# A graph network kernel: the catch-up of the first sums is laid over fifteen slots instead of nine

## The chip, the cores and the metric

The kernel runs on one core of a Trainium2 chip. The metric is the device time of one execution in microseconds; of the kernel before there are three timed runs and one profiled run. Times inside the run are given from the start of the profiled span.

## What is computed

The reference is four graph layers over 3,125 nodes with 64 features and 103,125 edges that are sorted by target node. Each layer takes h = relu(layernorm(x)) and adds a result to x:

```python
x = x + segment_sum(exp(-edge_weight)[:, None] * h[dst], src)          # layer 0
x = x + relu((segment_sum(h[src], dst) / max(deg, 1)) @ W + b)         # layer 1
x = x + mlp2(concat([h, segment_sum(edge_attr, src)]))                 # layer 2
x = x + mlp3(concat([h, mean of msg(h[dst], edge_attr) over src]))     # layer 3
```

Only two sums matter here, that of layer 0 and that of `edge_attr` in layer 2. The kernel computes both in one stage, `scatter_and_sum`, together with counts of edges between nodes that later layers use.

## The kernel before

`scatter_and_sum` does two things side by side, which `in_stream` interleaves in a fixed order on every engine.

The first is the stream of 75 blocks of 11 x 125 edges. For a block, ScalarE (ACT) copies the edge attributes into a row buffer (L700), TensorE (PE) turns them (L961) and projects them and works out the rank of each row (L969 to L978), VectorE (DVE) puts the projection into the row buffer (L788) and the places of the rows into `posbuf` (L794), and GpSimd (POOL) then sends the block to `sorted_rows` in DRAM with eleven indirect DMAs (L677). There are three row buffers, so ACT's copy for block b waits until POOL's DMAs of block b-3 have landed. With the fourth DMA of a block POOL also reports the block before it as landed.

The second is the sums: 25 rounds (one for each tile of 125 target nodes) of 13 steps. A step takes one pair of windows of 224 sorted rows. DVE makes the one-hots (L1148), ACT weighs and copies them (L739, L741), PE builds a matrix and counts (L1027, L1031), ACT copies the matrix (L724), and PE multiplies it with h and sums the attributes (L1012, L1015); two steps later DVE takes the counts (L909), three steps later it adds the sums (L921). The windows come in two batches for a round, one of seven pairs and one of six, with 14 and 12 window DMAs on the queue of SyncE (SP, L664). A batch is loaded when the blocks that it needs have landed and when PE has freed the same batch of the round before. Round d needs blocks 0 to 3d+3.

The order: the first nine blocks (0 to 8) go without any sums. Then nine blocks (9 to 17) carry the list `CATCH_UP`, 52 steps, which are rounds 0 to 3. Then a loop of nine turns, two rounds and six blocks in each, with 4, 4 and 5 steps to three blocks, does rounds 4 to 21 beside blocks 18 to 71; round 22 runs beside blocks 72 to 74, and rounds 23 and 24 (26 steps) come after the last block. A "slot" below is one block's share of this order: the parts of the block are placed after the slot's first steps, and what makes `posbuf` comes after its fourth step on DVE. What follows the stage (three dense layers, the sums of layer 1, the messages of layer 3) begins when it has ended.

```python
    for k, n in enumerate(CATCH_UP):
        with_steps(SUB + k // SUB, k % SUB, [(tile_at(x // NG), x % NG) for x in range(done, done + n)])
        done += n
    with engine.Fori(3, 12) as mm:
        three(mm * 2, Tile(mm * 2 - 2, mm - 1, 0))
```

Of the kernel before, what the change touches and what calls it, by code (L numbers as in the profile page):

```python
# [63 lines left out]
RING = 5  # L64
HELD = 10
SIX = 6
CATCH_UP = (6, 6, 6, 6, 6, 6, 6, 5, 5)

Tile = namedtuple("Tile", "d half odd")

# [377 lines left out]
def in_stream(engine, stages, beside, open_batch, step, close):  # L448

    slots = (range(0, 4), range(4, 8), range(8, NG))
    openings = [s0 for s0, _ in BATCHES]

    def block(m, i):

        return m * SUB + i, i, m

    def one_step(t, s):  # L460
        if s in openings:
            open_batch(t, openings.index(s))
        step(t, s)

    def with_steps(m, i, steps):
        stages[0](*block(m, i))
        for k, (t, s) in enumerate(steps):
            one_step(t, s)
            if k + 1 < len(stages):
                stages[k + 1](*block(m, i))  # L470

    def three(m, t):
        for i in range(SUB):
            with_steps(m, i, [(t, s) for s in slots[i]])

    for m in range(SUB):
        for i in range(SUB):
            for stage in stages:
                stage(*block(m, i))
            beside(m * SUB + i)  # L480
    done = 0
    for k, n in enumerate(CATCH_UP):
        with_steps(SUB + k // SUB, k % SUB, [(tile_at(x // NG), x % NG) for x in range(done, done + n)])
        done += n
    with engine.Fori(3, 12) as mm:
        three(mm * 2, Tile(mm * 2 - 2, mm - 1, 0))
        three(mm * 2 + 1, Tile(mm * 2 - 1, mm - 1, 1))
    three(NT - 1, tile_at(NT - 3))
    for d in (NT - 2, NT - 1):
        for s in range(NG):  # L490
            one_step(tile_at(d), s)
    close()


def tile_at(d):
    return Tile(d, d // 2, d % 2)
# [31 lines left out]
def scatter_and_sum(nc, g):  # L528
# [9 lines left out]
    with ExitStack() as ctx:  # L538
# [67 lines left out]
        with nc.Block() as block:  # L606
            @block.sync
            def _(sp):
# [41 lines left out]
                def open_batch(t, f):  # L650
# [11 lines left out]
                    for i in range(2 * (s1 - s0)):  # L662
# [3 lines left out]
                                     ).then_inc(filled[f], 16)  # L666

                in_stream(sp, [load], beside, open_batch, nothing, nothing)
                sp.wait_ge(g["weights_in"], 16 * 13)

# [23 lines left out]
            def _(act):  # L694
# [39 lines left out]
                def step(t, s):  # L734
# [17 lines left out]
                    if i == 3 and not (isinstance(t.d, int) and t.d == 0 and f == 0):  # L752
                        store_counts(*((t, 0) if f else (before(t, 0, 1)[0], 1)))

                in_stream(act, [prepare, empty_turned], beside, nothing, step,
                          lambda: [copy_matrix(tile_at(NT - 1), NG - 1), store_counts(tile_at(NT - 1), 1)])
                for i in range(2):
# [3 lines left out]
            def _(dve):  # L761
# [169 lines left out]
                def step(t, s):  # L931
# [7 lines left out]
                    if before(t, s, 3):  # L939
                        flush(*before(t, s, 3))  # L940

                rank(0, 0)
                end = tile_at(NT - 1)
                in_stream(dve, [nothing, prepare, rank_next, nothing, project], beside, open_batch, step,
                          lambda: [count(end, NG - 2), flush(end, NG - 3), count(end, NG - 1), flush(end, NG - 2), flush(end, NG - 1)])
                dve.wait_ge(counted, NG * NT)
# [1169 lines left out]
```

## Time and profile before

| what | us |
|---|---|
| median of three runs | 1987.02 (1985.37 to 1999.68) |
| profiled execution | 1985.34 |
| its span, first to last instruction | 1983.7 |
| POOL busy / PE busy in the span | 1111.1 / 1642.6 |
| mean granted TensorE clock | 0.878 of full speed |

1.6 us of the profiled execution lie outside the span. The stage of interest has its blocks on POOL from 63 to 1352 us. Full speed of TensorE is 2.4 GHz; a granted clock of 0.5 is the level of 1.2 GHz.

### The profile page before, as it was taken

The page shows a single profiled execution, that of the slowest core. Times are in us where ns is not written, and L with a number is a line of the kernel's source. Part 1 is how long each engine was busy: PE and PEld are TensorE (multiplying, and loading weights), DVE is VectorE, ACT ScalarE, POOL GpSimd, SP SyncE. Part 2 cuts the span into 40 slices and gives each one's busy share as a digit, 9 for nine tenths or more (in the row PEclk, how much of TensorE's full clock was granted, in tenths as well). Part 3 has the DMA queues.
Part 4 walks back from the last instruction along what each step waited for, and adds up shares of the span by engine and source line. Part 5 has one row for each costly group of instructions (what it writes and reads, how often), then busy time and mean ns, then how long its engine had stood idle before and what let it go on. Part 6 is the DMA issues. An engine that isn't in the chain of part 4 may idle for free. (4 is left out here: it accounts for less than half of the span.)

```text
span 1983.7 us, 57288 instructions
## 1 busy us (share of the span) xinstructions
PE 1642.6 (83%) x17793; PEld 1353.1 (68%) x17793; DVE 1261.3 (64%) x4369; ACT 1066.3 (54%) x2696; POOL 1111.1 (56%) x1006
## 2 busy tenths in 40 slices
PE   3783899988788888788888788879798689999996
PEld 0672677777677777676767677767496467777774
DVE  7445566756565656565556565656734678899884
ACT  0110677766566666666666666657401146666662
POOL 0577777787778787877788787872000022222220
PEclk8555799989899889898989999999896679999997
DMA  9125544544444444444445444443470089999993
GB/s 96 46 56 115 135 135 128 159 129 129 124 124 130 127 126 125 127 124 130 130 130 131 130 131 130 131 115 108 190 267 19 16 230 261 266 273 275 276 269 90
DMA packets 300954, 289.28 MB, mean 146 GB/s; under 512 B 114801, under 2 KB 253294, under 8 KB 300605
## 3 DMA queue, kind: packets, MB, share of 16 engines
q1 hardware_dynamic: 203311, 157.06, 31.2%
q0 software_dynamic: 73200, 68.11, 14.1%
q10 hardware_dynamic: 24221, 61.31, 10.3%
q8 instruction: 121, 1.98, 0.4%
q14 instruction: 101, 0.82, 0.1%
HBM read 206.00 MB, written 79.40 MB: 144 GB/s over the span
## 5 line engine op out<-in xcount | busy, mean ns | idle before, releaser
L677 POOL DMA_INDIRECT sorted_rows<-rowbuf,posbuf x825 | 1013.4, 1228 | 338.3 <-issue 301.6
L739 ACT ACTIVATE weighted<-one_hots,window 112x125 f32<-112x125 bf16 x1300 | 421.9, 399 | 202.2 <-DVE one_hots L1148 200.6
L1027 PE MATMUL ps_mat<-by_src,weighted 112*125 112x125 f32 x2600 | 384.2, 293 | 130.1 <-ACT by_src L741 122.4
L1027 PEld LDWEIGHTS ps_mat<-by_src,weighted 112*125 112x125 f32 x2600 | 332.0, 200 | 171.6 <-issue 88.9
L1697 POOL DMA_DIRECT2D window<-sorted_rows x150 | 82.6, 550 | 426.2 <-issue 226.6
L1671 ACT ACTIVATE by_src<-src_hot 112x500 f32<-112x500 bf16 x325 | 216.8, 674 | 136.1 <-PE ps_msg_t L1647 97.2
L909 DVE TENSOR_SCALAR_CACHE_REDUCE counts<-ps_mat 128x125 bf16<-128x125 f32 x650 | 161.1, 286 | 175.5 <-ACT mat L724 175.0
L1148 DVE TENSOR_TENSOR one_hots<-iota,keys_now 112x1000 bf16<-112x1000 f16 x325 | 219.5, 675 | 0.4
L741 ACT ACTIVATE by_src<-one_hots 112x500 f32<-112x500 bf16 x325 | 211.2, 650 | 0.0
L1647 PE MATMUL ps_msg_t<-by_src,msg 112*64 112x125 f32 x2600 | 211.2, 283 | 0.0
L1015 PE MATMUL ps_sums<-by_src,window 112*64 112x125 f32 x2600 | 206.2, 276 | 0.0
L1031 PE MATMUL ps_mat<-one_hots 112*128 112x125 bf16 x1300 | 202.4, 290 | 0.0
L724 ACT ACTIVATE mat<-ps_mat 125x250 f32<-125x250 f32 x325 | 119.2, 367 | 138.9 <-PE ps_mat L1031 138.4
L1634 PE MATMUL ps_p<-h_parts,turned 125*128 125x64 bf16 (+1 forms) x3900 | 179.5, 195 | 13.7 <-DVE turned L1606 13.6
L1634 PEld LDWEIGHTS ps_p<-h_parts,turned 125*128 125x128 bf16 x3900 | 140.0, 99 | 68.9 <-issue 40.0
L788 DVE TENSOR_SCALAR rowbuf<-ps_x 125x384 f32<-125x384 f32 (+1 forms) x150 | 78.0, 520 | 159.2 <-PE ps_x L978 157.2
L921 DVE TENSOR_TENSOR agg<-agg,ps_sums 128x375 f32<-128x375 f32 x300 | 162.4, 541 | 0.0
L1015 PEld LDWEIGHTS ps_sums<-by_src,window 112*64 112x64 f32 x2600 | 159.9, 140 | 0.0
L1614 DVE TENSOR_TENSOR msg<-ps_p,window 112x256 f32<-112x256 f32 x325 | 136.3, 420 | 32.5 <-DMA window<-sorted_rows 28.1
L969 PE MATMUL ps_x<-w1a_bot_twice,ea_t 128*125 128x128 f32 x900 | 141.9, 304 | 16.1 <-ACT ea_t L709 16.1
L1012 PE MATMUL ps_sums<-mat,h_now 125*64 125x125 f32 x1300 | 150.5, 303 | 0.0
L969 PEld LDWEIGHTS ps_x<-w1a_bot_twice,ea_t 128*125 128x125 f32 x900 | 121.1, 204 | 41.3 <-ACT ea_t L709 20.1
(271 smaller groups left out, 2114.3 us busy)
## 6 DMA issues: line engine op xcount, KB each, us to landing
window<-sorted_rows SPq DMA_DIRECT2D x650, 86.6 KB
window<-sorted_rows SPq DMA_DIRECT2D x500, 85.3 KB, 5.8
key_row<-key_rows ACTq DMA_DIRECT2D x77, 336.0 KB, 7.1
ea<-in_edge_attr_dram SPq DMA_DIRECT2D x75, 308.0 KB
count_ring<-counts SPq DMA_DIRECT2D x25, 832.0 KB, 6.8
sorted_rows<-rowbuf,posbuf POOLq DMA_INDIRECT x825
window<-sorted_rows POOLq DMA_DIRECT2D x150, 85.3 KB, 6.0
key_row<-key_rows ACTq DMA_DIRECT2D x26, 448.0 KB, 7.1
```

The lines of the kernel that those rows point to most:

```text
L677: nc.gpsimd.indirect_dma_start(g["rows"], bass.IndirectOffsetOnAxis(ap=posbuf[j][:, t:t + 1], axis=0), rowbuf[j][:, t, :], None).then_inc( ...
L739: nc.scalar.activation(weighted[0:PW, r, e, :], hot[:, r, OF_DST, 0:NP, e], ACT.Copy, scale=window[:, f, i, e // 2, e % 2, EA_W + M_W:EA_W ...
L741: nc.scalar.activation(by_src[:, r, :, :], hot[:, r, OF_SRC, 0:NP, :].rearrange("p c e -> p e c"), ACT.Copy).then_inc(weighed, 1)
L921: nc.vector.tensor_tensor(sums, sums, out[:, 0:3 * NP], ALU.add).then_inc(flushed, 1)
L969: nc.tensor.matmul(ps_x[0:EP, a // 3, a % 3 * 128:a % 3 * 128 + w], ea_t[0:w, a, 0:EP], wa2[0:w, 0:w], start=True, stop=True)
L1015: last = nc.tensor.matmul(out[j * D:(j + 1) * D, w * NP:(w + 1) * NP], window[:, f, i, w, j, 0:EA_W].bitcast(F32), by_src[:, r, 2 * w + j, ...
L1027: nc.tensor.matmul(ps_mat[slot3(s)][0:NP, 0, w * NP:(w + 1) * NP], weighted[0:PW, r, 2 * w + j, :], by_src[:, r, 2 * w + j, :], start=j == ...
L1031: last = nc.tensor.matmul(ps_mat[slot3(s)][:, 1, w * NP:(w + 1) * NP], hot[:, r, OF_SRC, :, 2 * w + j], hot[:, r, OF_DST, 0:NP, 2 * w + j] ...
L1148: return nc.vector.tensor_tensor(out, g["iota4"][:].unsqueeze(1).to_broadcast([PW, 2, NP, 4]), keys.rearrange("p k w j -> p k (w j)").unsq ...
L1634: last = nc.tensor.matmul(gathered_p(n)[:, 2 * w + j, :], turned[:, seventh(n), 2 * w + j, :], part[:, a * D:(a + 1) * D], start=a == 0, s ...
L1647: last = nc.tensor.matmul(ps_t[half:half + D, 0:NP], msg[:, seventh(n), s, :], by_src[:, seventh(n), s, :], start=n == 0 and s < 2, stop=n ...
L1671: nc.scalar.activation(by_src[:, seventh(n)], src_hot[:, n].rearrange("p c s -> p s c"), ACT.Copy).then_inc(cast, 1)
```

## The change

The list of the catch-up becomes 15 slots with 5, 5, 5, 5, 6 steps three times over: 78 steps, rounds 0 to 5, beside blocks 9 to 23. The loop has one turn less and begins with round 6 and block 24. The numbers of blocks, rounds and steps, and the 26 steps after the last block, stay the same.

```diff
-CATCH_UP = (6, 6, 6, 6, 6, 6, 6, 5, 5)
+CATCH_UP = (5, 5, 5, 5, 6) * 3
...
-    with engine.Fori(3, 12) as mm:
+    with engine.Fori(4, 12) as mm:
         three(mm * 2, Tile(mm * 2 - 2, mm - 1, 0))
         three(mm * 2 + 1, Tile(mm * 2 - 1, mm - 1, 1))
```

## Rows read from the trace of the kernel before

**Rows 1.** The page's first part: busy time, share of the span, instructions.
```profile
PE 1642.6 (83%) x17793; PEld 1353.1 (68%) x17793; DVE 1261.3 (64%) x4369; ACT 1066.3 (54%) x2696; POOL 1111.1 (56%) x1006
```

**Rows 2.** Windows: blocks 9 to 17, then 18 to 73; busy (instructions) of each engine, clock.
```profile
225.00:391.80 166.80, 155.56 (x1519) 131.72 (x1518) 112.95 (x444) 124.21 (x357) 122.98 (x99) 0.98 0.48 131
391.80:1335.70 943.90, 785.72 (x7408) 670.66 (x7404) 559.81 (x2177) 597.77 (x1695) 752.80 (x616) 0.92 0.48 128
```

**Rows 3.** POOL's waits, 225.0 to 391.8: total us, times, longest.
```profile
POOL sorted_rows L677 <- issue: 28.1, 92, 0.3
POOL sorted_rows L677 <- DVE posbuf L794: 15.4, 6, 4.4
```

**Rows 4.** POOL's waits, 391.8 to 1335.6.
```profile
POOL sorted_rows L677 <- issue: 180.0, 590, 0.6
POOL sorted_rows L677 <- DVE posbuf L794: 7.7, 15, 1.5
```

**Rows 5.** POOL in order of time: first DMA of blocks 9, 10, 16, 18, 24.
```profile
225.04 1.19 POOL L677 DMA_INDIRECT sorted_rows<-rowbuf,posbuf  x1 [0.30 <-issue]
...
242.66 1.19 POOL L677 DMA_INDIRECT sorted_rows<-rowbuf,posbuf  x1 [1.36 <-DVE posbuf L794]
...
357.74 1.33 POOL L677 DMA_INDIRECT sorted_rows<-rowbuf,posbuf  x1 [1.77 <-DVE posbuf L794]
...
391.80 1.19 POOL L677 DMA_INDIRECT sorted_rows<-rowbuf,posbuf  x1 [0.30 <-issue]
...
492.59 1.19 POOL L677 DMA_INDIRECT sorted_rows<-rowbuf,posbuf  x1 [0.30 <-issue]
```

**Rows 6.** DVE in order of time: `posbuf` of blocks 9, 16, 17, 18.
```profile
223.70 0.23 DVE L794 SCALAR_TENSOR_TENSOR posbuf<-best,in_order,given_positions 125x11 int32<-125x11 f32 x1
...
356.57 0.23 DVE L794 SCALAR_TENSOR_TENSOR posbuf<-best,in_order,given_positions 125x11 int32<-125x11 f32 x1
...
372.48 0.23 DVE L794 SCALAR_TENSOR_TENSOR posbuf<-best,in_order,given_positions 125x11 int32<-125x11 f32 x1
...
389.26 0.23 DVE L794 SCALAR_TENSOR_TENSOR posbuf<-best,in_order,given_positions 125x11 int32<-125x11 f32 x1
```

**Rows 7.** DVE: first one-hots of the slots of blocks 14, 15, 16, 17.
```profile
303.35 0.67 DVE L1148 TENSOR_TENSOR one_hots<-iota,keys_now 112x1000 bf16<-112x1000 f16 x1
...
320.98 0.67 DVE L1148 TENSOR_TENSOR one_hots<-iota,keys_now 112x1000 bf16<-112x1000 f16 x1
...
343.59 0.67 DVE L1148 TENSOR_TENSOR one_hots<-iota,keys_now 112x1000 bf16<-112x1000 f16 x1
...
358.80 0.67 DVE L1148 TENSOR_TENSOR one_hots<-iota,keys_now 112x1000 bf16<-112x1000 f16 x1
```

**Rows 8.** PE in order of time: two steps' beginnings, a block's projection, the step behind.
```profile
226.66 1.14 PE L1027 MATMUL ps_mat<-by_src,weighted 112*125 112x125 f32 x8
...
228.97 1.14 PE L1027 MATMUL ps_mat<-by_src,weighted 112*125 112x125 f32 x8
...
352.27 1.71 PE L969 MATMUL ps_x<-w1a_bot_twice,ea_t 128*125 128x128 f32 x12
...
354.97 1.06 PE L1027 MATMUL ps_mat<-by_src,weighted 112*125 112x125 f32 x8
```

**Rows 9.** DVE's waits, 225.0 to 391.8.
```profile
DVE keys_now L890 <- DMA window<-sorted_rows: 15.3, 5, 5.2
```

**Rows 10.** SP's queue in order of time: the first batch of round 3.
```profile
323.57 7.88 SPq L664 DMA_DIRECT2D window<-sorted_rows  x14
```

**Rows 11.** Code loading by queue, 225.0 to 391.8, then 492.6 to 1335.7: packets, MB.
```profile
q8 instruction: 13, 0.21, 0.6%
...
q8 instruction: 71, 1.16, 0.6%
```

**Rows 12.** PE behind a round's opening in the loop: two steps in a row.
```profile
530.31 2.01 PE L1027 MATMUL ps_mat<-by_src,weighted 112*125 112x125 f32 x8 [9.33 <-ACT by_src L741]
...
534.55 1.77 PE L1027 MATMUL ps_mat<-by_src,weighted 112*125 112x125 f32 x8
```

## The prediction

> **What bounds the kernel now.** I read the page first, and it misleads: PE is the busiest engine (1642.6 us), POOL has little more than half of the span [rows 1]. But the change lies in one stage, so the windows of that stage come next, cut where POOL begins a block (block 9 at 225.0 us, block 18 at 391.8, block 24 at 492.6) [rows 2, 5]. The reader is to see two regimes there. While the loop runs (blocks 18 to 73), POOL is busy 752.8 of 943.9 us. Its waits name 180.0 us as 590 gaps of "issue", 0.305 us each, which lie between any two indirect DMAs; nobody can be blamed for them, they belong to POOL's own price. Only 7.7 us in 15 waits are for `posbuf`, and 0.3 us of each is the same gap, so 3.2 us in 944 are true idleness [rows 2, 4]. In the loop POOL is the bound: (943.9 - 3.2) / 56 = 16.80 us a block, and PE, at 785.7 us, has slack. In the catch-up (blocks 9 to 17) it is the other way round: PE is busy 155.6 of 166.8 us at a clock of 0.98, and POOL waits 15.4 us in six waits for `posbuf`, that is 15.4 - 6 x 0.3 = 13.6 us of idleness [rows 2, 3]. A block takes 166.8 / 9 = 18.5 us there. Since POOL's 75 blocks are a serial queue from 63 us to 1352 us that everything later follows, an idle microsecond of POOL is a microsecond of the kernel, and these 13.6 us are nearly all there is to win.
>
> **Why POOL waits there.** PE gives the cost of a slot: a step is 228.97 - 226.66 = 2.31 us, the projection of a block 354.97 - 352.27 = 2.70 us [rows 8]. On DVE a slot of six steps takes 320.98 - 303.35 = 17.6 us, and one of five 358.80 - 343.59 = 15.2 us, each with the opening of a round's second batch in it [rows 7]; the difference is PE's step. POOL needs about 17 us for a block. So six steps to a block are slower than POOL, and five are faster. With the waits where a round opens a slot of six steps costs (357.74 - 242.66) / 6 = 19.2 us from block 10 to block 16, and both ends were released by `posbuf` [rows 5].
>
> **The change, part by part.**
>
> (1) Slots of five steps in place of six. From the places of blocks 16, 17 and 18, five steps lie between two `posbuf`s: 372.48 - 356.57 = 15.9 and 389.26 - 372.48 = 16.8, mean 16.35, openings included [rows 6]. For six steps: (356.57 - 223.70) / 7 = 18.98 from block 9 to 16 [rows 6]. The new order has, from `posbuf` of block 9 to that of block 24, twelve intervals of five and three of six: 12 x 16.35 + 3 x 18.98 = 253.1 us on the side of PE, ACT and DVE.
>
> (2) POOL's floor for the same 15 blocks, 9 to 23. In the catch-up a block without idleness is (166.8 - 13.6) / 9 = 17.02 us, in the loop 16.80 [rows 2 to 4]. The difference is in the DMAs themselves, 122.98 / 99 = 1.242 us against 752.80 / 616 = 1.222 [rows 2]. At 17.02 the 15 blocks need 255.3 us. Before they took 492.59 - 225.04 = 267.55 us [rows 5]. So the floor gives 12.3 us, and with 16.80 it would be 15.5.
>
> The Trainium skill has a reason for the longer DMAs (SBUF — State Buffer, "SBUF: two separate sides"): the descriptors of GpSimd's own DMAs can't be written while VectorE holds the port that the two share. By that rule the loss goes with the amount of VectorE's work, which the change moves but doesn't reduce, so the gain would be the whole 13.6 us of idleness and not 12.3. The rows don't say more than that DMAs are 20 ns longer where VectorE is denser.
>
> (3) What lies between floor and outcome. The two sums, 253.1 and 255.3, are almost the same pace, and when block 9 starts POOL has its `posbuf` only 225.04 - 223.93 = 1.1 us ahead, and 0.9 of that passes even where a start waits for it (357.74 against 356.80) [rows 5, 6]. So every slot that is late by more than what the slots before it have gained makes POOL idle again. Slots of six steps are late by 18.98 - 17.02 = 2.0 us, three times; each comes after four of five steps that gain 0.7 each, 2.7 in all. On the mean it just holds. Single openings are worse: the waits in the catch-up before go from 1.4 to 4.4 us [rows 3, 5]. I take 2.5 us for this, from 0 to 7, nearer to the low end because the leads add up over four slots. Gain 12.3 - 2.5 = 9.8 us.
>
> (4) Openings. A batch's 14 window DMAs take SP 7.9 us to issue after PE frees the last pair [rows 10], then the landing, one-hots and weighing; PE has six steps and at least one projection in that time, 6 x 2.31 + 2.7 = 16.6 us [rows 8], and DVE waited 15.3 us in five waits for seven openings [rows 9]. Twelve slots of five steps don't shorten that time, they put 15 blocks' work among 78 steps in place of 9 among 52, so the cover grows a little. But the catch-up now has eleven openings beside blocks 9 to 23, not seven. Its cost is inside the 16.35 and 18.98 above; it is the main rival below.
>
> (5) The gate for landed blocks. Round 4 now opens with the slot of block 19 and needs blocks 0 to 15, round 5 with the fourth step of block 21's slot and needs 0 to 18. POOL reports these with the fourth DMA of blocks 16 and 19, six us after their starts: 225 + 7 x 17 + 6 = 350 us and 401. A slot's first step comes some 14 us ahead of its block's DMAs (343.59 against 357.74) [rows 5, 7], so the steps come at about 381 and 426, and their windows are wanted 12 us sooner, at 369 and 414. No wait; cost nothing. From round 6 on it is the loop as before, in which this gate holds the rounds and POOL hides it.
>
> (6) One turn of the loop becomes straight code. Code loading is 13 packets in 166.8 us in the straight part (0.078 a us) and 71 in 843.1 us in the loop (0.084) [rows 11], so no more is loaded for a step in straight code. Nothing, and hidden by POOL in any case.
>
> (7) The end. After the last block there are 26 steps as before, and POOL's last block ends earlier by the gain; what follows moves as a whole.
>
> **Sum.** 9.8, say 10 us off the profiled execution: 1985.3 - 10 = 1975.3 us. The median of the three runs stands 1.7 us above the profiled one, so on its scale 1977; I name 1976 between the two. A measurement of this kernel can tell about 1%, 20 us, from no change (its three runs spread over 14 us), and the sum is half of that.
>
> **The rivals.**
>
> (a) Nothing is lost between: the leads hold, POOL never waits, and the loop's 16.80 counts: 13.6 to 15.5 us, 1970 to 1973. For it: PE at five steps has 15.2 us against 16.8. Against: the lead of 1.1 us at the start and eleven openings.
>
> (b) The wait for windows takes the place of the wait for PE. From bare slots: 12 x 15.2 + 3 x 17.6 = 235.2 us, and eleven openings at 15.3 / 5 = 3.1 us instead of at the mean of seven make 34, together 269 against 267.5 before: no gain. At 15.3 / 7 = 2.2 it is 259, 8 us better. So this rival ends between 0 and 5 us of gain, 1982 to 1987. For it: one such wait was 5.2 us [rows 9]. Against: both slots of [rows 7] have an opening in them and lost nothing.
>
> (c) Slower: TensorE's clock. In the loop PE stands still for 9.33 us where a round opens, and the steps behind it run at 1.2 GHz, one of them 534.55 - 530.31 = 4.2 us instead of 2.3 [rows 12]; the mean clock is 0.92 there and 0.98 in the catch-up [rows 2]. If PE's thinner work in the new slots lets the clock fall once a slot, each slot gets 1.9 us more. The change turns into a loss when the mean slot exceeds 267.55 / 15 = 17.8 us, and one slow step in each makes it 253.1 / 15 + 1.9 = 18.8, 14 us slower: 2000. Two would be 2028. Against: the 9 us pauses come from the landed gate, which (5) keeps away from these slots, and the slots of five steps in the catch-up had PE busy nearly all the time.
>
> The Trainium skill (TensorE: Matmul & The Clock Gate, "Loop structure matters more than you think") names just such a wait for a DMA in a loop as what drops the clock. By that rule more openings mean more slow spells; the row of the loop agrees, while seven openings in the catch-up, with waits up to 5.2 us on DVE, left the clock at 0.98.
>
> (d) It doesn't do what it says: POOL's idleness before is made up later, since the loop has slack on PE. Then the time stays at 1985 to 1987. Against: in the loop POOL is the bound and can't run faster than 16.8 us.
>
> **Chances.** Forecast (6 to 12 us gain) 0.60; (a) 0.12; (b) 0.17; (c) 0.05; (d) 0.06. The range takes in the forecast, (a) and (b) and the bounds of (2) and (3), and leaves out (c) and the end of (d): 1970 to 1986. Over 1% faster would need more than the whole idleness, 0.04 for what I haven't seen and for the spread of the runs; over 1% slower is the strong form of (c), 0.04; within 1% the rest.
>
> **What the changed profile would show.** If right: POOL's waits for `posbuf` between the starts of blocks 9 and 24 come to 2 to 4 us beyond the plain gaps, block 24 starts near 483 us in place of 492.6, blocks 24 to 74 keep 16.8 us, and the step of all later events is the same 10 us. (a) would show block 24 at 478 to 480. (b) would show 25 us or more of DVE waiting for windows before block 24. (c) would show a granted clock below 0.9 in that stretch. Wrong in (2) would be a block without idleness at over 17.3 us. The prediction would also fail if the lead in the loop depends on how it is entered, so that blocks 24 to 74 change by more than 3 us.

## The result, and the profile after

The kernel after the change takes 1973.1 us (median of 13 runs, 1968.71 to 1982.27) against 1987.02 us before (13 runs, 1978.91 to 1999.68). The ratio is 0.9936, with a 95% interval from 0.9916 to 0.9955: 0.64% faster, 9 to 17 us. The profiled execution after is one of the longer ones, 1981.2 us with a span of 1979.6, so span against span shows only 4.1 us; where the other microseconds of that one execution are is told below.

The windows of the same stretches of the changed kernel (busy us and instructions of PE, PE's weight loads, DVE, ACT, POOL; clock, DMA share, GB/s): blocks 9 to 23, then 24 to 73.

```profile
226.10:484.80 258.70, 239.55 (x2296) 203.41 (x2295) 172.10 (x678) 186.16 (x535) 202.78 (x166) 0.96 0.50 133
484.80:1325.40 840.60, 710.63 (x6629) 605.38 (x6627) 501.15 (x1945) 534.65 (x1518) 672.98 (x551) 0.91 0.48 128
```

The 15 blocks from 9 to 23 take 258.7 us where they took 267.55 [rows 5]. The clock over these blocks is 0.96; over the same 15 blocks before it was 0.96 too. POOL in order of time, the first DMA of blocks 9, 17, 22, 24 and 74:

```profile
226.07 1.19 POOL L677 DMA_INDIRECT sorted_rows<-rowbuf,posbuf  x1 [2.33 <-DVE posbuf L794]
...
363.09 1.19 POOL L677 DMA_INDIRECT sorted_rows<-rowbuf,posbuf  x1 [1.27 <-DVE posbuf L794]
...
448.76 1.19 POOL L677 DMA_INDIRECT sorted_rows<-rowbuf,posbuf  x1 [1.14 <-DVE posbuf L794]
...
484.75 1.19 POOL L677 DMA_INDIRECT sorted_rows<-rowbuf,posbuf  x1 [2.98 <-DVE posbuf L794]
...
1325.38 1.19 POOL L677 DMA_INDIRECT sorted_rows<-rowbuf,posbuf  x1 [0.30 <-issue]
```

The reader is to see that POOL's waits are few and short now. Block 24 starts at 484.8 us, 7.8 us sooner than before [rows 5], and block 74 at 1325.4, 10.3 sooner than the 1335.7 us at which the second window of [rows 2] ends. For the comparison of kernels I use one number throughout, POOL's idleness: at the start of each of the blocks 10 to 24, the gap before the first DMA less the 0.3 us that lie before every DMA, summed over the 15 starts. It is 13.7 us before the change and 5.7 here. Block 9's own wait is left out of it, and that wait is 0 in the profile of before and 1.1 to 5.8 us in eleven of the other thirteen, whatever their order. So the number has to be read with two others. From the start of block 8 to that of block 24, with block 9's wait inside, the kernel before takes 285.3 us and the changed one 277.4. And straight code with the old order (experiment 1) comes to 16.7 us of idleness and 288.3 us from block 8 to 24: two profiles of the same order of steps differ by 3 us.

DVE's waits in the same stretch of the changed kernel:

```profile
DVE counts L909 <- ACT mat L724: 37.6, 45, 2.4
DVE keys_now L890 <- DMA window<-sorted_rows: 23.9, 6, 6.3
DVE rowbuf L788 <- PE ps_x L978: 19.0, 11, 2.0
```

So DVE still waits 4 us on the mean, six times, for the windows of a batch. This was to become the loose thread of my explanation.

**The rest of the run.** The last one-hots of the stage (the 325th step) in the time-ordered view, kernel before, then the changed kernel:

```profile
1399.56 0.67 DVE L1148 TENSOR_TENSOR one_hots<-iota,keys_now 112x1000 bf16<-112x1000 f16 x1
```
```profile
1390.89 0.67 DVE L1148 TENSOR_TENSOR one_hots<-iota,keys_now 112x1000 bf16<-112x1000 f16 x1
```

From there to the end of the span it is 1983.7 - 1399.56 = 584.1 us before and 1979.6 - 1390.89 = 588.7 after. In a second profile of the changed kernel it was 594.7, and in one of the variant with 21 slots 583.3. The edit changes nothing in that part, and the time there doesn't go with the kernel: it is where the executions differ by chance. Of the 10.3 us by which block 74 is sooner, 1.6 go between it and these one-hots (63.9 us before, 65.5 after) and 4.6 behind them, which leaves the 4.1 of the span. The windows of 1600 to 1930 us, in the stage of the messages, before and after:

```profile
1600.00:1930.00 330.00, 325.35 (x6077) 256.42 (x6078) 288.96 (x917) 209.21 (x327) 90.33 (x162) 0.99 1.07 268
```
```profile
1600.00:1930.00 330.00, 320.15 (x6003) 251.54 (x6004) 282.62 (x903) 206.91 (x324) 87.26 (x162) 1.00 1.05 263
```

The DMA share in that stage is 1.05 to 1.07, and the time behind the sums goes with the rate: over the thirteen profiles in which this window cuts about the same part of the stage, it falls from 594 us or more at 258 and 259 GB/s to 581.1 at 270. That is why the profiled executions alone would have shown a third of the gain.

### The profile page after: what moved, and what is told of

Read it like the earlier page. It is cut to its first block and busy times, and to the rows that moved or that the text cites. A ratio compares the mean times of both kernels' runs of the same rounds, so it can differ in the third digit from the quotient of the medians.

```text
span 1979.6 us, 57012 instructions
## 1 busy us (share of the span) xinstructions
PE 1652.9 (83%) x17793; PEld 1360.8 (69%) x17793; DVE 1260.1 (64%) x4369; ACT 1065.2 (54%) x2696; POOL 1107.9 (56%) x1006
## 5 line engine op out<-in xcount | busy, mean ns | idle before, releaser
L1027 PE MATMUL ps_mat<-by_src,weighted 112*125 112x125 f32 x2600 | 393.5, 298 | 161.7 <-ACT by_src L741 161.6
L1027 PEld LDWEIGHTS ps_mat<-by_src,weighted 112*125 112x125 f32 x2600 | 339.1, 204 | 205.8 <-issue 127.2
```

Source lines behind the costliest of these rows:

```text
L1027: nc.tensor.matmul(ps_mat[slot3(s)][0:NP, 0, w * NP:(w + 1) * NP], weighted[0:PW, r, 2 * w + j, :], by_src[:, r, 2 * w + j, :], start=j == ...
```

## The experiments

Theory A is that of the prediction: POOL is idle because a slot of six steps is slower, by TensorE's pace, than POOL's own 16.9 us for a block. Theory B: the gain comes from straight code in place of a turn of the loop. Theory C: POOL is idle because the windows come late where a round opens, and the slots' pace matters less. One profile of each kernel gives the idleness; the ratio is that of its timed runs to those of the kernel before on the same chip. The sets ran on different chips, so ratios of different sets are compared with care.

| kernel | block 9 at | block 24 at | POOL idle, blocks 10 to 24 | ratio to before (95%) |
|---|---|---|---|---|
| before | 225.0 | 492.6 | 13.7 | 1 |
| changed | 226.1 | 484.8 | 5.7 | 0.9936 (0.9916 to 0.9955) |
| changed, again | 227.2 | 482.7 | 0.4 | 0.9926 (0.9902 to 0.9951) |
| straight code, old pace | 229.3 | 498.4 | 16.7 | 1.001 (0.9984 to 1.0036) |
| three slots 9, 9, 8 | 226.8 | 507.0 | 29.2 | 1.0031 (1.0008 to 1.0054) |
| 21 slots | 226.1 | 478.5 | 0.1 | 0.9938 (0.9913 to 0.9963) |
| 21 slots, again | 227.2 | 480.2 | 0.6 | 0.9906 (0.9879 to 0.9933) |
| six first | 231.3 | 486.4 | 1.1 | 0.9939 (0.9914 to 0.9964) |
| before, half the tensor work | 225.2 | 488.4 | 11.2 | one run, 1984.58 us |
| before, windows pair by pair | 227.7 | 489.4 | 9.3 | 0.9964 (0.9934 to 0.9993) |
| before, both | 227.7 | 481.5 | 1.9 | one run, 1967.46 us |
| changed, windows late | 230.1 | 523.2 | 41.2 | one run, 2014.34 us |
| changed, pair by pair | 224.7 | 480.4 | 0.1 | 0.9923 (0.9898 to 0.9948) |
| 21 slots, pair by pair | 226.6 | 481.3 | 0.1 | 0.9869 (0.9831 to 0.9906) |

**1. Straight code with the old pace.**

```diff
-CATCH_UP = (5, 5, 5, 5, 6) * 3
+CATCH_UP = (6, 6, 6, 6, 6, 6, 6, 5, 5, 4, 4, 5, 4, 4, 5)
```

> The list has 15 slots, as in the changed kernel, but with the old pace: 6 x 7, 5, 5, and then 4, 4, 5, 4, 4, 5 as the loop would do them; the loop begins at 4. Theory A (the gain is POOL's idleness, which a slot makes when its steps take longer than POOL's 16.9 us for a block): as before the change; POOL is idle 13 to 14 us between the starts of blocks 9 and 24, block 24 starts at 492.6 within 1.5 us, ratio to before 0.999 to 1.001. Theory B (the gain comes from straight code in place of a turn of the loop): as the changed kernel, block 24 near 485, ratio 0.994.

POOL was idle 16.7 us, 3 us more than in the profile of before and outside the expected 13 to 14, and the ratio is 1.001: the kernel before, in time and in where it waits. Block 24 at 498.4 missed the expected 492.6 by 5.8 us; of these, blocks 8 and 9 had already started 2.7 and 4.3 us late in that execution, and from block 9 to 24 it is 269.1 us, as against 267.6. Theory B falls. What matters is how the steps are laid over the blocks.

**2. A steeper catch-up.**

```diff
-CATCH_UP = (5, 5, 5, 5, 6) * 3
+CATCH_UP = (9, 9, 8)
...
-    with engine.Fori(4, 12) as mm:
+    with engine.Fori(2, 12) as mm:
```

> The catch-up is done in three slots of 9, 9 and 8 steps, the loop begins at 2. Theory A: the three slots need 26 x 2.31 + 3 x 3.4 = 70 us of TensorE and some 5 us at openings where POOL needs 51, so POOL is idle about 24 us there in place of 13.7: block 24 starts near 503, ratio to before 1.005. Theory C (POOL waits because windows come late at openings, so the cost goes with the number of openings, which does not change up to block 17): idleness stays at 13 to 15 us, ratio 1.000. Theory B: a turn more in the loop, about 13 us slower, but spread over the loop and not within blocks 9 to 12.

The starts of blocks 10, 11 and 12 on POOL, in order of time:

```profile
251.54 1.19 POOL L677 DMA_INDIRECT sorted_rows<-rowbuf,posbuf  x1 [8.27 <-DVE posbuf L794]
...
278.35 1.19 POOL L677 DMA_INDIRECT sorted_rows<-rowbuf,posbuf  x1 [10.29 <-DVE posbuf L794]
...
306.28 1.19 POOL L677 DMA_INDIRECT sorted_rows<-rowbuf,posbuf  x1 [11.53 <-DVE posbuf L794]
```

All the idleness, 29.2 us, stands in these three gaps, and it goes with the steps per slot as Theory A has it (24 us expected, of which 19 are pace and 5 openings). It is 5 us more than that sum and 10 more than pace alone, which hints at openings. The ratio, 1.0031, is 6 us; 10 were expected, and lie within its interval (2 to 11 us). POOL was idle 15.5 us longer than before, so more than half of that did not show in the time. In its profile the 15 blocks took 12.6 us more and not 15.5, since they were cheaper here once free of idleness (16.73 us a block, 16.92 before), and blocks 24 to 74 took 3.5 us less, which is the scatter of that stretch (see the end of the next section).

**3. Twenty-one slots.** `CATCH_UP = (5,) * 20 + (4,)`, and the loop begins at 5.

> The catch-up is spread over 21 slots, twenty of five steps and one of four (104 steps), the loop begins at 5. Theory A: no slot is slower than POOL, so of the 5.7 us of idleness that the changed kernel still has between blocks 9 and 24 about half goes, block 24 near 482, block 74 near 1322, ratio to before 0.992. Theory B: a second turn saved, as much again as the first, ratio 0.987. Theory C: openings are as many per step, so idleness stays at 5 to 8 us and the ratio at 0.994.

> The 21 slots of five steps again, for a closer time. Its profile had POOL at block 24 4 to 6 us sooner than the changed kernel's two profiles, but the ratio was the same. If the spread was only noise: ratio to before 0.991 to 0.992; if something later takes the 4 us back: 0.993 to 0.994.

POOL's waits in this kernel between blocks 9 and 24:

```profile
POOL sorted_rows L677 <- issue: 49.7, 163, 0.3
POOL sorted_rows L677 <- DVE posbuf L794: 0.9, 3, 0.3
```

Not one gap is longer than the plain 0.3 us. The price of a block is then all that is left: (478.5 - 226.1) / 15 = 16.83 us. The gain in time was not seen in the first set (0.9938) and was in the second (0.9906); the two intervals overlap. The idleness that is gained over the changed kernel is 5.6 us by its first profile and 0.3 by its second. So the size, 0 to 6 us beyond the change, stays open; no set has both kernels on one chip.

**4. The slot of six first.** `CATCH_UP = (6, 5, 5, 5, 5) * 3`.

> The same 15 slots and 78 steps with the slot of six ahead of the four of five. Theory A with leads (a slot of six needs the lead of those before it): idleness up to block 24 grows by the 2.0 us of the first six, to 7 to 8 us, block 24 near 487, ratio to before 0.995. Without an effect of leads: 5.7 us as in the changed kernel, block 24 at 484.8, ratio 0.994.

Idleness 1.1 us, all of it at block 10 behind the first slot of six, and the ratio, 0.9939, is that of the change. The expected loss through leads isn't there. From then on `posbuf` was up to 11 us ahead of POOL. In that execution POOL started block 9 5 us late, behind `posbuf`, and the 1.1 us leave this wait out; counted from the start of block 8, blocks 8 to 23 took 276.2 us here and 277.4 and 275.3 in the two profiles of the changed kernel. The order of fives and sixes makes no difference that shows.

**5. Half of TensorE's matrix work, in the kernel before.**

```diff
-                        for j in range(2):
+                        for j in range(1):
                             nc.tensor.matmul(ps_mat[slot3(s)][0:NP, 0, w * NP:(w + 1) * NP], weighted[0:PW, r, 2 * w + j, :],
-                                             by_src[:, r, 2 * w + j, :], start=j == 0, stop=j == 1)
+                                             by_src[:, r, 2 * w + j, :], start=j == 0, stop=True)
```

and the same for the count matmuls.

> The kernel before, with half of the matmuls of a step's matrix and counts left out (one of the two halves of each window), so that a step needs some 0.8 us less of TensorE (1.5 in place of 2.31). Sums and counts are therefore of half the edges. Theory A (TensorE's pace in slots of six is what makes POOL wait): the six-step slots fall below POOL's 16.9 us, POOL's idleness from block 10 to 24 falls from 13.7 to under 4 us. Theory C (windows that come late at a round's opening): idleness stays at 10 us or more, and stands at the blocks behind openings (11, 15).

The edit did less than was meant, as these starts of three steps behind block 11's projection show:

```profile
264.78 0.70 PE L1027 MATMUL ps_mat<-by_src,weighted 112*125 112x125 f32 x4 [0.38 <-ACT by_src L741]
266.80 0.70 PE L1027 MATMUL ps_mat<-by_src,weighted 112*125 112x125 f32 x4 [0.30 <-ACT by_src L741]
269.50 0.70 PE L1027 MATMUL ps_mat<-by_src,weighted 112*125 112x125 f32 x4 [0.19 <-ACT by_src L741]
```

A step takes 2.02 us in place of 2.31, not 1.5, because TensorE now waits for ScalarE's `by_src`. Six steps and a block's own matmuls, from a stretch without a wait for windows, take 242.98 - 226.78 = 16.2 us where the kernel before has 244.45 - 226.66 = 17.8. Even so it is below POOL's price, and against Theory A idleness fell only from 13.7 to 11.2 us, less than the 3 us by which two profiles of one order differ. Most of it stood where Theory C has it: gaps of 4.1, 2.5, 2.3 and 2.4 us ahead of blocks 11, 13, 15 and 16. DVE's wait for windows before block 24 went up, from 29.9 to 34.4 us: work that TensorE saves in a round is cover taken from the windows. TensorE's clock fell as well, to 0.88 over these blocks from 0.96, and to 0.81 from 250 to 275 us, where TensorE waits 3.19 us at the opening of round 1 and the projection behind it takes 3.10 us; the one behind the shorter wait of before (2.33 us) takes 2.52, and one at full clock 1.71 [rows 8]. So part of what an opening costs here is the slower clock behind it. A slot's bare pace by itself was not the whole cause.

**6. Later windows, in the changed kernel.**

```diff
+                    if isinstance(t.d, int) and t.d < 6:
+                        at_least(sp, extra_in, 7 * 16 * (t.d * 2 + f))
+                        for e in range(7):
+                            sp.dma_start(pad[:].rearrange("p j e -> p (j e)")[:, e * 32:e * 32 + 32],
+                                         g["rows"][0:WIN, 0:16].rearrange("(i j) e -> i j e", j=2)).then_inc(extra_in, 16)
```

> The changed kernel with seven small extra DMAs on SP's queue ahead of each batch of windows in the catch-up, some 3.7 us more of issue before each of the twelve batches. Theory A (pace alone; openings are covered): POOL's idleness from block 10 to 24 stays at 4 to 8 us. Theory C: the first batch of each round is not covered, its five or six openings cost 3.7 us each, and idleness grows by 15 us or more, to over 20.

SP's queue in order of time at the two batches of round 1, and then, from POOL's waits between blocks 9 and 24, the row for `posbuf` (block 9's own wait of 6.1 us is in it):

```profile
245.21 6.21 SPq L665 DMA_DIRECT2D pad<-sorted_rows  x7
255.55 8.02 SPq L670 DMA_DIRECT2D window<-sorted_rows  x14
...
274.04 4.53 SPq L665 DMA_DIRECT2D pad<-sorted_rows  x7
280.31 7.38 SPq L670 DMA_DIRECT2D window<-sorted_rows  x12
```
```profile
POOL sorted_rows L683 <- DVE posbuf L800: 49.3, 9, 8.2
```

The extra DMAs put the windows off by 6 to 10 us, not by 3.7, and idleness rose to 41.2 us. The dose was larger than meant, but the answer is clear: an opening has no cover to spare, and late windows reach POOL. Idleness is 27.5 us above the kernel before, and the one run, 2014.34 us, is 26.4 above that kernel's median on the same chip. This is the best sign in the study that an idle microsecond of POOL is one of the kernel.

**7. Windows pair by pair.** SP waits for each pair that TensorE frees instead of the last of a batch, so the 14 DMAs are issued while the round before is still in work.

```diff
-                    if not (isinstance(t.d, int) and t.d == 0):
-
-                        sp.wait_ge(freed, t.d * NG - (NG - s1))
-                        alone(sp, g)
...
                     for i in range(2 * (s1 - s0)):
+                        if i % 2 == 0 and not (isinstance(t.d, int) and t.d == 0):
+                            sp.wait_ge(freed, t.d * NG - (NG - s0 - i // 2 - 1))
+                            alone(sp, g)
```

In the changed kernel, with a run of it unchanged beside it:

> The changed kernel once more, as the base of this set: ratio to before 0.994, POOL's idleness from block 10 to 24 about 5 us.

> The changed kernel, but SP loads each pair of windows as soon as TensorE has freed that pair, not a batch when its last pair is free. Theory C (what idleness is left comes from windows that come late): VectorE's 24 us of waits for windows before block 24 fall to under 8, POOL's idleness from 5.7 to about 1, ratio to before about 0.991. Theory A without C: nothing changes, 0.994. Possible loss: SP's loads of edge attributes stand behind more waits.

Idleness was 0.1 us. DVE's waits for windows before block 24 fell from 21.7 us in the unchanged one to 12.7, where under 8 were expected, and these were two waits, ended at 414 and 462 us. Before them SP stood still for POOL's report of landed blocks, 52.8 us in three waits:

```profile
SPq L1051 <- PE ps_sums L1014: 53.4, 32, 3.9
SPq L1051 <- POOLq L682: 52.8, 3, 24.6
```

But the unchanged kernel beside it had only 0.4 us of idleness itself, not 5.7, and the ratios are equal (0.9926 and 0.9923). What is left after the change is too little for this to show in time.

In the kernel before, where there is more to find:

> The kernel before (nine slots) with the windows loaded pair by pair. Theory C (late windows at openings are most of POOL's idleness, as half the tensor work took only 2.5 of 13.7 us away): idleness from block 10 to 24 falls to under 4 us, block 24 starts near 482, ratio to before 0.995 or less. Theory A (six steps of 2.31 us and a block's own work are slower than POOL by 0.7 us a slot even with no opening): 5 to 9 us are left, block 24 near 487, ratio 0.997.

Its POOL in order of time (starts of blocks 10 to 14, line numbers one lower):

```profile
245.52 1.19 POOL L676 DMA_INDIRECT sorted_rows<-rowbuf,posbuf  x1 [1.34 <-DVE posbuf L793]
...
263.51 1.19 POOL L676 DMA_INDIRECT sorted_rows<-rowbuf,posbuf  x1 [1.54 <-DVE posbuf L793]
...
281.32 1.19 POOL L676 DMA_INDIRECT sorted_rows<-rowbuf,posbuf  x1 [1.43 <-DVE posbuf L793]
...
299.11 1.19 POOL L676 DMA_INDIRECT sorted_rows<-rowbuf,posbuf  x1 [1.30 <-DVE posbuf L793]
...
317.12 1.19 POOL L676 DMA_INDIRECT sorted_rows<-rowbuf,posbuf  x1 [1.33 <-DVE posbuf L793]
```

This is the clearest picture of the study. With the windows in time, DVE waits for none between 225 and 391 us, and the uneven gaps of before (1.4 to 4.4 us) have become even ones: the slots of six shown are 17.8 to 18.0 us long, and up to block 16 each costs POOL 1.0 to 1.5 us. That even part, 8.0 us in seven blocks, is pace; 13.6 us stood at these blocks before, and the rest was openings. Idleness as a whole is 9.3 us, with 1.3 at block 21, where the loop has begun. By the numbers written down beforehand this is neither Theory C's under 4 us nor quite Theory A's 5 to 9, and nearer to A.

The ratio, 0.9964, is 7 us, but it doesn't come from the catch-up alone. In the profile block 24 starts 3.2 us sooner than before, block 74 1.2 us later (POOL is idle some 11 us in the loop, where it was 3.7), and the last one-hots 3.9 us sooner; what lies between those two is in experiment 8. Then both together:

> The last one with half of a step's matrix and count matmuls left out as well (sums and counts are of half the edges). If pace and late windows are the two causes and no third, the idleness from block 10 to 24 is under 1.5 us. If a third engine's pace holds the slots of six (ScalarE and VectorE are next to TensorE), it stays at 4 us or more.

1.9 us, between the under 1.5 of two causes and the 4 of a third engine. Less tensor work alone takes 2.5 us off the 13.7, timely windows alone 4.4, both 11.8. From block 8 to 24 it is 285.3 us before, then 282.0, 281.2 and 272.5. What each does alone is hardly more than the 3 us of scatter, and only both together stand clear of it. So there are two causes, and what is left for a third is at most 1.9 us. That both take off more than the two single steps added up (6.9 us) fits a slot that is held by the slower of the two, but with one profile of each kernel this is argued and not shown.

**8. Twenty-one slots and windows pair by pair.**

> 21 slots of five steps and windows loaded pair by pair: both causes removed for longer. POOL never idle from block 10 on, block 24 near 478, ratio to before 0.990 to 0.992, not better than the 21 slots alone by more than 2 us since POOL is the bound in both.

The ratio is 0.9869 (0.9831 to 0.9906) at a median of 1968.46 us, the shortest of all kernels that do the whole work. The 21 slots alone, on the same chip, have a mean of 1974.6 us against 1967.9 here, 6.7 us more (3 to 10.5 by the spread of the runs), where at most 2 were expected. POOL was idle 0.1 us as in 21 slots alone, and block 24 was no sooner (481.3 against 478.5 and 480.2), so what it has over them can't come from this stretch. The profiles show a place at the end of the stage. The start of block 74 on POOL, from the time-ordered view, and DVE's last one-hots of the stage:

```profile
1322.71 1.41 POOL L676 DMA_INDIRECT sorted_rows<-rowbuf,posbuf  x1 [0.31 <-issue]
```
```profile
1381.89 0.67 DVE L1147 TENSOR_TENSOR one_hots<-iota,keys_now 112x1000 bf16<-112x1000 f16 x1
```

Between them lie 59.2 us, where the changed kernel has 1390.89 - 1325.38 = 65.5. In the other two kernels that load pair by pair it is 58.8 and 60.5, in the eight full ones that don't, 61.8 to 66.8. The last two rounds run with no block beside them, and once block 74 has begun DVE's longest wait for windows is 4.33 us in the changed kernel and 0.96 here: some 5 us that belong to the loading and not to the catch-up. With 21 slots they showed in the time. In the changed kernel they did not (0.9923 against 0.9926; the mean is 1.5 us less, from 5.4 less to 2.4 more); the two findings agree within their intervals.

## Why the prediction was right, and where it was not

The forecast was 1976 us and a gain of 10; measured were 1973.1 and, by the ratio, 12.7 (9 to 17).

The bound: right. POOL was the bound in the loop and idle in the catch-up, and in every kernel whose idleness up to block 24 was 8 us or more away from the 13.7 us of before, the time moved to the same side, though not always by as much (27.5 us more idle and 26.4 slower in experiment 6, 15.5 and 6 in experiment 2).

(1) and (2), the two sums: the measured stretch is 258.7 us. The floor was sized at 17.02 us a block; free of idleness it was (258.7 - 5.7) / 15 = 16.87 in the first profile, (482.7 - 227.2 - 0.4) / 15 = 17.01 in the second and 16.83 with 21 slots. So the floor gave up to 3 us more than the 12.3 that I had taken. The 17.02 came from nine blocks; over the same 15 blocks the kernel before has (267.55 - 13.7) / 15 = 16.92. The Trainium skill's rule (SBUF — State Buffer, "SBUF: two separate sides") would have given 13.6; the profiles lie on both sides of it and don't decide, since the starts and ends of their stretches scatter by 2 us.

(3), the loss to leads: 2.5 us taken, 5.7 and 0.4 found. The mean of the two, 3.0, is near the 2.5, and with profiles that scatter like this it is in part luck; the mechanism given for it isn't borne out. Experiment 4 put the slot of six first and lost nothing by it, and with windows pair by pair 0.1 us was left, though the unchanged kernel beside it had only 0.4.

"Why POOL waits there" is the step that failed. It named TensorE's pace as the cause, from slots of 17.6 and 15.2 us, and (4) said that the cover of the windows grows a little and that openings are inside the averages. They were inside the averages, which is why the sum came out right: luck in so far as the cause was half right. But experiments 5, 6 and 7 show that the late windows are a cause of their own, of 4 to 6 us beside the 8 us of pace. (4) itself had TensorE at 16.6 us for six steps and a projection, which is below POOL's 17.0; the rest of a block's matmuls was missing there, and the slot without a wait took 17.8. (4) also set eleven openings after against seven before. The seven belong to nine blocks. Beside blocks 9 to 23 lie 78 steps and eleven openings in either order. Rival (b) had the right part in it and the wrong sign: openings did not take back the gain, since DVE's waits at them rather fell when the steps were laid thinner. It waited 29.9 us for windows between blocks 9 and 24 before, and 23.9 and 21.7 after. The sign named for (b), 25 us or more, could hardly tell, since the kernel before was above it already.

(5), (6): as forecast. SP's own waits in the changed kernel between 240 and 484 us show what holds the windows, the pairs that PE frees and hardly the landed blocks (5.5 us in two waits, where none was forecast):

```profile
SPq L1052 <- PE ps_sums L1015: 121.1, 12, 22.0
SPq L1052 <- POOLq L683: 5.5, 2, 5.2
```

and straight code was worth nothing (experiment 1).

(c): the clock over blocks 9 to 23 was 0.96 before and after; the new slots did not slow it down. Where the experiments gave TensorE longer waits or less work, it did fall: to 0.91 with late windows (TensorE's waits up to 9.0 us) and to 0.88 with half the matrix work. The Trainium skill (TensorE: Matmul & The Clock Gate, "Loop structure matters more than you think") has a clock that drops in a loop that waits 8 us for a DMA before its matmuls. The late windows agree with it; in the changed kernel TensorE's longest wait in this stretch was 3.2 us, so it doesn't test that case.

(a), (d): (d) falls with block 74, which kept the 7.8 us of block 24 and came 10.3 sooner. (a), no idleness at all, is what 21 slots and the second profile of the change came near.

What was not forecast: blocks 24 to 74 took 840.6 us, 2.5 less than before. In the second profile of the changed kernel it was 839.3, 3.8 less, and more than 3 us had been named as a sign of being wrong. But straight code with the old order takes 839.3 too, so it is the 843.1 of before that stands out. The kernel before had 3.7 us of idleness there in its profile, the changed one 0.3; with the old pace in straight code it was 0.9, and with 21 slots 3.3, so it is scatter of the executions and not the change.

## What to carry to other kernels

Where one queue must never run dry, lay the other work so that no interval of it is longer than the queue's own price per item, and spread a backlog over as many intervals as that takes; going further (21 slots) brings little. An average per slot can be right while its cause is wrong: two causes that hide each other show only when each is removed alone and then both, and in more than one profile if the single effects are near the scatter. And with runs of one kernel that spread over 14 to 20 us, read such a change at the place where it acts (the start of a block), not in the span of one profile.

## What the runs showed of the hardware

- Between two indirect DMAs that don't wait, POOL has a gap of 0.30 us; with the 1.19 us of the DMA, eleven make 16.4 us. Some DMAs take longer (the mean over blocks 9 to 23 was 1.22 to 1.25 us), and a block free of idleness took 16.7 to 17.05 us in the fourteen profiles.
- Seven small DMAs (112 rows of two times 64 bytes) on SP's queue took 4.5 to 6.2 us to issue, 0.65 to 0.9 us each, in experiment 6, more than the 0.5 to 0.7 us of a window DMA of 85 KB there. The larger transfers were the cheaper ones to issue.
- The stage of the messages, with the DMA share at 1.05 or more, is where executions of kernels that are the same there differ: the part of the run behind the sums took between 581.1 and 594.7 us in fourteen profiles, and less the higher the rate in the window of 1600 to 1930 us was (258 to 270 GB/s in the thirteen that can be compared). That the rate sets the time is argued and not shown.
- TensorE's clock can undo part of a saving on TensorE: half of the matrix work left out took the granted clock from 0.96 to 0.88 over blocks 9 to 23 (experiment 5).
